# Seven of seventeen low parts per head move from POOL to VectorE's pairs

## The diff under test

The list of the band steps that POOL takes a low part beside is cut to those of the first half. So POOL makes ten low parts per head, and in the second half VectorE makes all low parts in pairs. The number of VectorE's instructions stays the same: seven of 128x512 per head become 128x1024.

```diff
 BAND_STEPS = [u * TILES + place for u in range(HALVES) for place in range(TILES) if IN_BAND[u][place]]
-POOL_AT = {s: (s - 2) // 2 * 2 for s in BAND_STEPS if s >= 2}
+POOL_AT = {s: (s - 2) // 2 * 2 for s in BAND_STEPS[:len(BAND[0])] if s >= 2}
 POOL_STEPS = list(POOL_AT.values())
```

## The program it belongs to

```python
# x (1024, 128), kv (6404, 128); 16 heads of 64, 4 groups of keys and values
Q, K, V = layernorm(x) @ Wq, kv @ Wk, kv @ Wv        # Q and K then turned by their position
scores = einsum('hqd,hkd->hqk', Q, K) / 8
rel = clip(abs(q_pos - k_pos), 0, 383)
scores = scores + rel_pos_bias[:, rel]
attn = softmax(where(mask, scores, -1e9), axis=-1)
x = x + einsum('hqk,hkd->hqd', attn, V).reshape(1024, 1024) @ Wo
x = x + tanh(layernorm(x) @ weight @ aux_weight1 @ aux_weight2 + bias)
```

## Baseline

| | before |
|---|---|
| time, median of 3 | 1921.48 us (1920.58 to 1924.02) |
| profiled execution: time, span | 1925.14 us, 1923.4 us |
| PE busy | 1791.8 us (93%) |
| VectorE (DVE) busy | 1767.7 us (92%) |
| ScalarE (ACT) busy | 1616.0 us (84%) |
| POOL busy | 465.9 us (24%) |
| low parts by VectorE, both forms | 816, 878.4 us busy |
| low parts by POOL | 272, 338.2 us busy |
| mean granted clock of TensorE | 0.982 |

### Its profile

The page is one execution under the profiler, slowest core; times in us unless marked ns, Lnnn a source line. Parts: engine busy times, 40 slices in busy tenths (PEclk is TensorE's granted clock), DMA queues, the critical chain, the costliest instruction groups (busy, mean ns, idle before and its releaser), DMA issues. The chain is left out here.

```text
span 1923.4 us, 48492 instructions
## 1 busy us (share of the span) xinstructions
PE 1791.8 (93%) x18750; PEld 1150.9 (60%) x18750; DVE 1767.7 (92%) x2806; ACT 1616.0 (84%) x3189; POOL 465.9 (24%) x405
## 2 busy tenths in 40 slices
PE   3675899999999999999999999999999999999987
PEld 2452466666666666666656666666656666666656
DVE  7775899999999999999989999999999999999985
ACT  1364999998989999999989999999989999999953
POOL 3531122222122222222221212222222212122250
PEclk9987999999999999999999999999999999999999
DMA  6365000000012100000003000000113000000100
GB/s 215 117 185 188 21 8 26 7 26 7 13 36 75 44 6 26 8 26 7 32 25 88 27 5 25 6 28 6 37 35 92 7 26 7 7 24 4 35 2 12
DMA packets 46710, 75.54 MB, mean 39 GB/s; under 512 B 6448, under 2 KB 28336, under 8 KB 46480
## 3 DMA queue, kind: packets, MB, share of 16 engines
q1 hardware_dynamic: 46480, 72.44, 12.0%
HBM read 53.89 MB, written 18.53 MB: 38 GB/s over the span
## 5 line engine op out<-in xcount | busy, mean ns | idle before, releaser
L1060 ACT ACTIVATE prob<-s_ps 128x512 f32<-128x512 f32 x1632 | 981.2, 616 | 140.4 <-DVE s_ps L1175 106.3
L1186 DVE TENSOR_TENSOR prob_lo<-prob 128x1024 bf16<-128x1024 f32 (+1 forms) x816 | 878.4, 1082 | 43.8 <-ACT prob L1060 39.8
L1009 PE MATMUL o_ps<-values,prob 128*128 128x129 f16 x6528 | 790.6, 221 | 4.9 <-DVE prob_lo L1186 2.6
L1048 ACT ACTIVATE seen<-a_ps 128x512 bf16<-128x512 f32 (+1 forms) x1264 | 756.2, 606 | 7.2 <-PE a_ps L968 6.2
L1011 PE MATMUL o_ps<-values,prob_lo 128*128 128x65 f16 x6528 | 746.8, 193 | 0.0
L1009 PEld LDWEIGHTS o_ps<-values,prob 128*128 128x128 bf16 x6528 | 606.6, 98 | 199.4 <-DVE prob_lo L1186 13.7
L1011 PEld LDWEIGHTS o_ps<-values,prob_lo 128*128 128x128 bf16 x6528 | 589.8, 98 | 175.6 <-issue 2.2
L968 PE MATMUL a_ps<-k_seek,q_seek 128*128 128x512 f16 (+1 forms) x1664 | 613.6, 374 | 41.3 <-DVE negmax L1218 14.0
L1244 POOL TENSOR_TENSOR prob_lo<-prob 128x512 bf16<-128x512 f32 x272 | 338.2, 1243 | 1292.9 <-DVE prob_lo L1186 1292.9
L990 PE MATMUL s_ps<-q_hihi,k_hilo 128*128 128x512 f16 x1632 | 621.0, 380 | 3.1 <-ACT prob L1060 3.1
L991 PE MATMUL s_ps<-q_low,k_high 128*128 128x512 f16 x1632 | 619.9, 380 | 0.0
(11 more groups left out here) (124 smaller groups left out, 611.3 us busy)
## 6 DMA issues: line engine op xcount, KB each, us to landing
table<-bias_scr SPq DMA_DIRECT2D x16, 896.0 KB, 4.5
v_scr<-vst SPq DMA_DIRECT2D x13, 516.0 KB, 4.8
values<-v_scr SPq DMA_DIRECT2D x24, 258.0 KB, 2.8
k_scr<-parts SPq DMA_DIRECT2D x12, 512.0 KB, 3.3
k_hilo<-k_scr SPq DMA_DIRECT2D x48, 128.0 KB, 2.9
q_scr<-parts SPq DMA_DIRECT2D x8, 512.0 KB, 3.6
q_hihi<-q_scr SPq DMA_DIRECT2D x64, 64.0 KB, 2.2
ctxT<-in_ctxT SPq DMA_DIRECT2D x13, 256.0 KB, 7.1
```

Of the source, the lines that this page charges most:

```text
L1009: pe.matmul(acc, prob_hi[:, buf(h, s), rows, 1], values[:, t, :], start=(place == 0 and r % 2 == 0), stop=False, skip_group_check=True)
L1048: act.activation(to, a_ps[:, bank(u, i), 0:w], ACT.Copy).then_inc(s_copy, 1)
L1060: act.activation(prob[:, buf(h, s), :], s_ps[:, s % S_BUFS, :], ACT.Exp, scale=1.0 / SCALE).then_inc(s_exp, 1)
L1186: dve.tensor_tensor(prob_lo[:, bufs, :], prob[:, bufs, :], prob_hi[:, bufs, :, 1], ALU.subtract).then_inc(s_lo, 1)
```

## Measured

Run time went up by 1.4%.

The kernel takes 1947.86 us after the change (median of 4, 1946.92 to 1950.56), against 1921.03 us before (median of 4): a ratio of 1.0138, with a 95% interval of 1.0125 to 1.015. That is 26.8 us or 1.4% slower, 1.68 us per head.

A forecast was written before the change was run, and what follows sets the result against it. VectorE and TensorE were taken to bound the kernel together; 3.7 us added per head, less up to 0.8 and 1.1 us, left 1.8 to 2.6 us, 29 to 42 us for 16 heads: 1955 us, 8 in 10 between 1937 and 1968.

The forecast's parts named there:

- The added work, 7 x 0.53 = 3.7 us per head: Second half of each head: seven VectorE singles (0.60 us start to start) become pairs (1.13 us), adding 3.7 us per head.
- It can't be caught up in the first half: First half's stretch: VectorE is busy for 52.26 of 53.80 us, and the few buffers allow only some steps of delay.
- TensorE loses nothing by waiting for the pair in place of POOL's part: Second half: TensorE's wait for POOL's low part becomes one for the pair, which changes nothing else on its side.
- Up to 0.8 us per head come back because POOL no longer slows VectorE's singles: Second half: nine singles average 779 ns against 690 ns undisturbed, put down to POOL; at most 0.8 us per head returns.
- Only the 1.1 us of idle time before pairs can be filled, the short gaps before other instructions can't: Moved parts' stretch: of VectorE's 2.16 us idle, only 1.1 us before pairs that waited, mostly for exponentials, can be filled.
- VectorE and TensorE bound the kernel together: Stretch of one head's seven moved low parts, 50.60 us: VectorE is busy for 48.44 us, TensorE for 50.25 us.
- The way to the other side: Rival: TensorE alone sets the pace, POOL's end returns 0.8 us per head, about 1909 us; faster by over 0.2%: 0.05.

## Afterwards

### Why the prediction was right, and where it was not

A low part is what VectorE or POOL makes of an exponential by a subtraction, for TensorE to multiply with. VectorE makes it for one step (a single, 128x512) or for two at once (a pair, 128x1024). The time of a half is read from one adding up of a half's output by POOL to the next.

The main cause: seven VectorE instructions per head, the singles of the second half, became pairs, twice as wide. That is 3.7 us of work in a half where it found 2.0 us of gaps to fill; the other 1.7 us per head delay TensorE. With the wider instructions alone, and POOL's work kept, the kernel took 1949.13 us against 1920.48 us, the whole loss of the change (1947.86 us against 1921.03 us). With POOL's seven parts left out and VectorE's work kept it took 1920.61 us against 1920.48 us.

- *The added work, 7 x 0.53 = 3.7 us per head*: held. VectorE's low parts of the second half's stretch went from 30.1 to 33.7 us of busy time.
- *It can't be caught up in the first half*: held. That half lasts 49.58 us before and after; the second half grew from 54.71 to 56.41 us, and 16 x 1.70 = 27.2 us is close to the measured 26.8 us.
- *TensorE loses nothing by waiting for the pair in place of POOL's part*: held. Its wait for low parts stayed at 0.6 us in that half, and with POOL's parts kept and only the singles widened the kernel was as slow as after the change (1949.13 us).
- *Up to 0.8 us per head come back because POOL no longer slows VectorE's singles*: wrong. I read it from a mean, 779 ns against 690 ns over nine singles, two of which belong to the next head's first half. The excess sits on two of the nine, one of 1.25 us and one of 0.96 us, and both run beside POOL's adding up of the output, which stays. After the change the pair at the place of the first takes 1.71 us from start to start in place of 1.13 us. Leaving POOL's seven parts out alone changed nothing (ratio 1.0003).
- *Only the 1.1 us of idle time before pairs can be filled, the short gaps before other instructions can't*: wrong. Five gaps of 0.14 to 0.24 us before the bias additions were waits for TensorE's scores, though the profile puts down no releaser for them: each of these additions starts 0.03 to 0.04 us after the end of the matmul that makes its scores. All five closed, and with them 2.0 us were filled. (The 1.1 us and the 2.16 us of all idle time that it was taken from are read from two different windows; in the window of the 1.1 us VectorE was idle for 2.25 us.)
- *VectorE and TensorE bound the kernel together*: not quite. With VectorE's seven singles left out, 4.2 us less per head, the time was 1919.12 us (ratio 0.9989), and the second half still lasted 54.7 us. So VectorE did not set the pace. TensorE, busy for 54.30 of 54.70 us there, did, though no run made its work shorter; VectorE had room for about 2 us. Past that room VectorE sets it: after the change it is busy for 55.62 of 56.40 us.
- *The way to the other side, in which TensorE alone sets the pace, the added work fits into VectorE's gaps and POOL's end gives back 0.8 us per head (1909 us)*: its first part held, the others did not. The gaps took 2.0 of the 3.7 us, and POOL's end gave back nothing.

The two wrong terms err in opposite directions: one gave back up to 0.8 us too much, the other filled 0.9 us too little. So 3.7 us less up to 0.8 us and less 1.1 us made 1.8 to 2.6 us per head, 29 to 42 us in all, and the runs showed 3.7 less 2.0 = 1.7 us per head, 26.8 us in all. The forecast of 1955 us was 7 us high. The direction and its reason held; that it came so close is in part luck, since the errors offset each other. The room shows with three of the seven parts moved as well: 1.6 us of added work per head took the kernel from 1920.22 to 1923.04 us, a ratio of 1.0014.

### What to carry to other kernels

Two engines that are busy for 96% and 99% of a stretch need not both be its limit: take work away from one, and if the stretch stays as long, that engine didn't set the pace and has room. That room is worth counting from the timeline, start to start, with the short gaps that the profile names no releaser for, because work beyond it came on the path in full here, 1.7 us of 3.7 us per head. A relief that is read from a mean should be traced to the single instructions that carry it, and to what ran beside them.

### What the runs showed of the hardware that was not expected

How much POOL's work costs VectorE depends on which VectorE instruction it meets. With POOL's seven low parts, and VectorE's singles with them, two steps later in the second half, so that they met VectorE's own low parts (both inputs in SBUF), five of those seven were 0.85 us longer and one 0.60 us, and the kernel took 1975.32 us against 1920.48 us. With the same order and POOL's seven parts left out it took 1923.68 us; part of the loss may be TensorE's own wait for POOL's parts, 0.7 us per head. Where POOL's parts met the bias additions of the scores and the near pieces of the search for the largest score (one input in PSUM), they cost nothing: leaving them out gave 1920.61 us. POOL itself takes 1.04 us where it meets only those, and 1.42 us where a join (an instruction that keeps the larger of two pieces of the search, both in SBUF) was still running on VectorE when it began.
